# Splitting and projecting the head of a cross-attention and expert kernel slice by slice, with the query behind six passes of V

### What is the reference?

```python
def layer(x, context):                 # x 100x512, context 361x512 on each core
    xn = layernorm(x)
    q = xn @ Wq.T                      # 32 heads of 16
    k, v = deinterleave(context @ Wk_rows.T, context @ Wv_rows.T)
    q, k = rmsnorm(q), rmsnorm(k)      # per head
    x = x + softmax(q @ k.T * 16 ** -0.5) @ v
    h = layernorm(x)
    s = softmax(h @ gate_w.T); cw = top 6 of 16, others 0
    return x + sum(cw[:, e] * (silu(h @ w_gate[e].T) * (h @ w_up[e].T)) @ w_down[e].T for e in range(16))
```

### What was edited?

The context and key-weight load goes first (its slice 0 in two parts), then x, half of the value weights, the query weights and the other half. Splits are made per slice. Key tile 0 keeps only slice 0 in float32 and uses passes for the rest. x is transposed behind the first V passes, and the query's product stands behind six passes of V. The rsqrt of the query is a batch of its own. The query's transposes go to two banks, and its two masked copies are shared by ScalarE and VectorE. Units 3 to 9 are loaded in quarters with new waits, unit 7 no longer waits for the scores, and the subtraction of units 3 and 4 moves one place later on VectorE.

```diff
--- before.py
+++ after.py
@@ -64,14 +64,16 @@
...
-    BATCHES = [range(0, 4)]
+    BATCHES = [range(0, 3), range(3, 4)]
...
+    HI_CASES = [(0, 0), (1, 0), (0, 1)]
...
+    IN_SLICES = range(RAW_Q, FIRST_LATER)
...
+        ck_first = sem("ck_first")
...
-            eng.wait_ge(raw_in[raw_index(u)], 16 * sum(raw_index(n) == raw_index(u) for n in range(u + 1)))
+            eng.wait_ge(raw_in[raw_index(u)], 16 * sum(KT if n in IN_SLICES else 1 for n in range(u + 1) if raw_index(n) == raw_index(u)))
...
+        def turned_query(i):
+            bank = (turning(ITEMS.index(("q", 0))), q_bank)[i]
+            return bank[:, 0:KT // 2 * P].rearrange("p (k t) -> p k t", k=KT // 2)[:, :, 0:N]
...
+            first = D + MT[0][1]
+            sp.dma_start(ck[:, 0, 0:first], ck_in[:, 0, 0:first]).then_inc(ck_first, 16)
+            sp.dma_start(ck[:, 0, first:CW], ck_in[:, 0, first:CW]).then_inc(ck_landed[0], 16)
+            for k in range(1, KT):
+                sp.dma_start(ck[:, k, :], ck_in[:, k, :]).then_inc(ck_landed[k], 16)
             sp.dma_start(x_sb[:, :], x_in).then_inc(head_in, 16)
-            for k in range(KT):
-                sp.dma_start(ck[:, k, :], ck_in[:, k, :]).then_inc(ck_landed[k], 16)
+            halves = [slice(i * KT // 2, (i + 1) * KT // 2) for i in range(2)]
+            sp.dma_start(w_v[:, halves[0], :], w_qv[1][:, halves[0], :]).then_inc(wv_in[0], 16)
             for i in range(2):
-                ks = slice(i * KT // 2, (i + 1) * KT // 2)
-                sp.dma_start(w_q[:, ks, :], w_qv[0][:, ks, :]).then_inc(wq_in[i], 16)
-            for i in range(2):
-                ks = slice(i * KT // 2, (i + 1) * KT // 2)
-                sp.dma_start(w_v[:, ks, :], w_qv[1][:, ks, :]).then_inc(wv_in[i], 16)
+                sp.dma_start(w_q[:, halves[i], :], w_qv[0][:, halves[i], :]).then_inc(wq_in[i], 16)
+            sp.dma_start(w_v[:, halves[1], :], w_qv[1][:, halves[1], :]).then_inc(wv_in[1], 16)
...
-                if u == RAW:
-                    sp.wait_ge(scores_done, STEPS)
                 if before is not None:
                     sp.wait_ge(lo_made, before + 1)
@@ -320,13 +327,25 @@
                     sp.wait_ge(scores_done, STEPS)
                 elif i == RAW_V:
-                    sp.wait_ge(wv_lo_made, 2)
+                    sp.wait_ge(wv_lo_made, KT)
                 elif i == RAW_Q:
                     sp.wait_ge(kq_done, ITEMS.index(("q", 0)) + 1)
                 elif i >= RAW_CK:
                     sp.wait_ge(kq_done, len(ITEMS))
-                    sp.wait_ge(c_lo_made, 2)
-                sp.dma_start(raw[i][:, :, :], w_moe[3 * j + which]).then_inc(raw_in[i], 16)
+                    sp.wait_ge(c_lo_made, KT)
+                if u == 1:
+                    sp.wait_ge(wq_in[1], 16)
+                elif u == 2:
+                    sp.wait_ge(wv_in[1], 16)
+                elif RAW_CK <= u < FIRST_LATER:
+                    wait_raw(sp, u - 2)
+                if u in IN_SLICES:
+                    for k in range(KT):
+                        sp.dma_start(raw[i][:, k, :], w_moe[3 * j + which, :, k, :]).then_inc(raw_in[i], 16)
+                else:
+                    sp.dma_start(raw[i][:, :, :], w_moe[3 * j + which]).then_inc(raw_in[i], 16)
...
@@ -399,8 +418,7 @@
...
                 for e in range(RH):
-                    last = nc.scalar.activation(q_t[:, :, e, :], turning(p)[:, :].rearrange("p (k t) -> p k t", k=KT)[:, :, 0:N],
-                                                ACT.Copy, scale=parity[:, e:e + 1])
+                    last = nc.scalar.activation(q_t[:, 0:KT // 2, e, :], turned_query(0), ACT.Copy, scale=parity[:, e:e + 1])
                 last.then_inc(q_t_made, 1)
...
-            def key_weights_hi(i):
-                ks = slice(i * KT // 2, (i + 1) * KT // 2)
-                for k in range(i * KT // 2, (i + 1) * KT // 2):
-                    sc.wait_ge(ck_landed[k], 16)
-                nc.scalar.activation(wk_parts[0][:, ks, :], ck[:, ks, 0:D], ACT.Copy).then_inc(wk_hi_made, 1)
...
+            def key_weights_hi(k):
+                sc.wait_ge(ck_first if k == 0 else ck_landed[k], 16)
+                nc.scalar.activation(wk_parts[0][:, k, :], ck[:, k, 0:D], ACT.Copy).then_inc(wk_hi_made, 1)
...
+            key_weights_hi(0)
+            context_hi(0)
+            for k in range(1, KT):
+                context_hi(k)
+                key_weights_hi(k)
+            value_weights_hi(0)
+            squares(0)
+            value_weights_hi(1)
+            squares(1)
             sc.wait_ge(xt_done, 1)
-            nc.scalar.activation(xt[:, :, :].rearrange("p k t -> p (k t)"), v0_bank[:, 0:KT * N], ACT.Copy).then_inc(xt_made, 1)
-            context_hi(0)
-            key_weights_hi(0)
-            context_hi(1)
-            key_weights_hi(1)
-            squares(0)
-            squares(1)
+            nc.scalar.activation(xt[:, :, :].rearrange("p k t -> p (k t)"), tr_bank[0][:, 0:KT * N], ACT.Copy).then_inc(xt_made, 1)
             squares(2)
-            value_weights_hi(0)
-            value_weights_hi(1)
+            value_weights_hi(2)
+            rsqrt_guess(0)
+            value_weights_hi(3)
             squares(3)
-            rsqrt_guess(0)
+            rsqrt_guess(1)
             keys_turned(0)
+            copy_v(1)
             query_turned()
-            copy_v(1)
...
+            def query_turned():
+                p = ITEMS.index(("q", 0))
+                dve.wait_ge(tr_done, N_ORDER.index(p) + 1)
+                dve.wait_ge(parity_made, 1)
+                for e in range(RH):
+                    last = nc.vector.tensor_scalar(q_t[:, KT // 2:KT, e, :], turned_query(1), parity[:, e:e + 1], None, ALU.mult)
+                last.then_inc(q_t_made, 1)
...
-            def key_weights_lo(i):
-                ks = slice(i * KT // 2, (i + 1) * KT // 2)
-                dve.wait_ge(wk_hi_made, i + 1)
-                nc.vector.tensor_tensor(wk_parts[1][:, ks, :], ck[:, ks, 0:D], wk_parts[0][:, ks, :].bitcast(F32),
+            def key_weights_lo(k):
+                dve.wait_ge(wk_hi_made, k + 1)
+                nc.vector.tensor_tensor(wk_parts[1][:, k, :], ck[:, k, 0:D], wk_parts[0][:, k, :].bitcast(F32),
                                         ALU.subtract).then_inc(wk_lo_made, 1)
...
             nc.vector.memset(warm[:, :], 0.0).then_inc(warm_made, 1)
             nc.vector.memset(carrier[:, :], 0.0)
+            dve.wait_ge(id_made, 2)
+            nc.vector.tensor_reduce(parity[:, :], id32.rearrange("p (r e d) -> p e r d", e=RH, d=HD), AX.XY, ALU.add).then_inc(parity_made, 1)
+            key_weights_lo(0)
+            context_lo(0)
+            for k in range(1, KT):
+                context_lo(k)
+                key_weights_lo(k)
+            value_weights_lo(0)
...
             sums(0)
             sums(1)
             sums(2)
-            value_weights_lo(0)
             value_weights_lo(1)
-            sums(3)
             newton_steps(0)
             normed(0)
+            value_weights_lo(2)
+            sums(3)
+            value_weights_lo(3)
+            newton_steps(1)
             normed(3)
             normed(1)
+            query_turned()
...
             split_lo(0)
@@ -633,7 +663,6 @@
             split_hi(2)
...
-            split_lo(3)
...
-            split_lo(4)
+            split_lo(3)
...
-            ahead = 5
+            ahead = 4
...
             def project_first_keys():
-                t = 0
-                for k in range(KT):
-                    pe.wait_ge(ck_landed[k], 16)
-                    last = nc.tensor.matmul(projected(0), ck[:, k, D:D + MT[t][1]], ck[:, k, 0:D], start=(k == 0), stop=(k == KT - 1))
-                last.then_inc(kq_done, 1)
-            def project_k(t, ks):
-                p = ITEMS.index(("k", t))
-                r0, rows = MT[t]
-                for k in ks:
-                    pe.wait_ge(c_lo_made, 2 * k // KT + 1)
-                    pe.wait_ge(wk_lo_made, 2 * k // KT + 1)
-                    for n, (a, b) in enumerate(CASES):
-                        last = nc.tensor.matmul(projected(p), c_parts[a][:, k, r0:r0 + rows], wk_parts[b][:, k, :],
-                                                start=(k == 0 and n == 0), stop=(k == KT - 1 and n == 2))
-                if ks[-1] == KT - 1:
-                    last.then_inc(kq_done, 1)
+                pe.wait_ge(ck_first, 16)
+                nc.tensor.matmul(projected(0), ck[:, 0, D:D + MT[0][1]], ck[:, 0, 0:D], start=True, stop=False)
+            def project_keys(k):
+                def product(t, n):
+                    a, b = HI_CASES[n]
+                    r0, rows = MT[t]
+                    return nc.tensor.matmul(projected(ITEMS.index(("k", t))), c_parts[a][:, k, r0:r0 + rows], wk_parts[b][:, k, :],
+                                            start=(k == 0 and n == 0), stop=(k == KT - 1 and n == 2))
+                ts = range(1 if k == 0 else 0, MTS)
```

(112 more changed lines are left out.)

### Where does the old version spend its time?

How to read it: one execution, slowest core, us unless ns; L and a number is a source line. 1 busy time by engine, 2 the same in 40 slices (tenths; PEclk the granted TensorE clock), 3 DMA queues, 4 the chain that set the end, 5 groups by cost and what they waited for, 6 DMA issues and landing times.

```text
span 147.0 us, 2230 instructions; the slowest of 8 cores (145.4 to 147.0 us)
## 1 busy us (share of the span) xinstructions
PE 137.8 (94%) x865; PEld 96.1 (65%) x865; DVE 117.7 (80%) x141; ACT 93.2 (63%) x95; POOL 2.0 (1%) x18
## 2 busy tenths in 40 slices
PE   0997999999898999999999999999999999999992
PEld 0514747766674777777777777777777777777781
DVE  0436377999988699989989899898989989798341
ACT  4146162486888799859767695977778785931110
POOL 3000000000000100000000000000000000000000
PEclk9999999999999999999999999999999999999999
DMA  4999999999507999999999999999999999400001
GB/s 96 205 312 299 325 351 326 330 355 341 203 0 256 292 290 310 314 319 363 339 321 348 343 339 343 352 341 334 328 346 346 341 350 328 198 0 4 0 0 56
DMA packets 6387, 39.11 MB, mean 266 GB/s; under 512 B 830, under 2 KB 1030, under 8 KB 2154
## 3 DMA queue, kind: packets, MB, share of 16 engines
q1 hardware_dynamic: 6378, 38.98, 80.3%
HBM read 38.77 MB, written 0.20 MB: 265 GB/s over the span
## 4 chain that ended last, share of the span: by engine, by line
PE 86%; DMA 7%; issue 2%; ACT 2%; DVE 1%; SPq 1%
PE g_bank L916 21%; PE u_bank L916 21%; PE y_bank L937 19%; DMA ck<-in_ck 7%; PE v_bank L774 6%; PE k_bank L760 4%; PE s_bank L801 3%; PE at_bank L927 3%; PE q_bank L743 2%; PE acc_bank L820 2%; ACT probs L424 1%; PE lg_bank L966 1%; PE g_bank L966 1%; SPq L303 1%; PE k_bank L750 1%
## 5 line engine op out<-in xcount | busy, mean ns | idle before, releaser
L528 DVE TENSOR_TENSOR w_lo<-raw,w_hi 128x2048 fp32r<-128x2048 f32 x33 | 74.6, 2284 | 0.1
L379 ACT ACTIVATE w_hi<-raw 128x2048 fp32r<-128x2048 f32 x29 | 55.3, 1918 | 9.5 <-DMA raw<-in_w_moe 6.9
L937 PE MATMUL y_bank<-w_hi,a_hi 128*100 128x512 f32 x40 | 15.8, 395 | 0.0
L937 PE MATMUL y_bank<-w_hi,a_lo 128*100 128x512 f32 x40 | 15.7, 394 | 0.0
L937 PE MATMUL y_bank<-w_lo,a_hi 128*100 128x512 f32 x40 | 15.7, 392 | 0.0
L498 ACT ACTIVATE a_hi<-at_bank 128x400 fp32r<-128x400 f32 x11 | 5.5, 504 | 15.7 <-PE at_bank L927 15.6
L916 PE MATMUL u_bank<-w_hi,h_hi 128*100 128x512 f32 x44 | 14.3, 407 | 0.0
L916 PE MATMUL g_bank<-w_hi,h_hi 128*100 128x512 f32 x44 | 13.9, 396 | 0.1
L916 PE MATMUL u_bank<-w_hi,h_lo 128*100 128x512 f32 x44 | 13.8, 394 | 0.0
L916 PE MATMUL g_bank<-w_lo,h_hi 128*100 128x512 f32 x44 | 13.8, 394 | 0.0
L916 PE MATMUL u_bank<-w_lo,h_hi 128*100 128x512 f32 x44 | 13.7, 393 | 0.0
(11 more groups left out here) (139 smaller groups left out, 176.7 us busy)
## 6 DMA issues: line engine op xcount, KB each, us to landing
raw<-in_w_moe SPq DMA_DIRECT2D x33, 1024.0 KB, 16.6
ck<-in_ck SPq DMA_DIRECT2D x4, 448.0 KB, 7.5
w_q<-in_w_qv SPq DMA_DIRECT2D x2, 512.0 KB, 11.5
w_v<-in_w_qv SPq DMA_DIRECT2D x2, 512.0 KB, 13.3
x_sb<-in_x SPq DMA_DIRECT2D x1, 200.0 KB
out<-x SPq DMA_DIRECT2D x2, 100.0 KB
gate_w<-in_gate SPq DMA_DIRECT2D x1, 32.0 KB, 13.5
```

The source lines that it names most:

```text
L379: nc.scalar.activation(part(u, 0)[:, :, :], raw[raw_index(u)][:, :, :], ACT.Copy).then_inc(hi_made, 1)
L528: nc.vector.tensor_tensor(part(u, 1)[:, :, :], raw[raw_index(u)][:, :, :], part(u, 0)[:, :, :].bitcast(F32), ALU.subtract).then_inc(lo_mad ...
L937: last = nc.tensor.matmul(y_bank[0:N, :], a_parts[j % 2][a][:, f, :], part(u, b)[:, f, :], start=(j == 0 and f == 0 and n == 0), stop=(j = ...
```

### How long did it take before?

| | |
|---|---|
| time, median of 3 | 149.29 us |
| profiled execution, its time | 148.75 us |
| its span (slowest core) | 147.0 us |
| spans of the 8 cores | 145.4 to 147.0 us |
| TensorE busy | 137.8 us (94%) |
| VectorE busy | 117.7 us (80%) |
| ScalarE busy | 93.2 us (63%) |
| bytes moved, mean rate | 39.11 MB, 266 GB/s |
| chain that ended last | PE 86%, DMA 7%, issue 2%, ACT 2% |

### What was expected?

TensorE was taken as the bound in the head after 12.17 us and in the experts' loop. The keys' 4.4 us gain, less 0.9 and 0.5 us, was taken to leave about 3.1: 146.2 us, range 144.9 to 148.2.

### Did it help?

New time over old: 1.0303, so slower.

The change made the kernel slower. The changed kernel's undisturbed runs took 153.29 and 154.63 us; the kernel before took 149.46 us (median of 4, 148.94 to 149.85). The ratio is 1.0303, 95% interval 1.0208 to 1.0399; forecast was 146.2 us. The lines of "after" come from a second run of the same kernel (152.49 us, span 150.7 us, against a median of 148.19 us for the kernel before on that chip).

The account below looks back on a forecast made before the run.

Parts of the forecast that it names:

- The keys finish earlier by splitting and multiplying slice by slice: Head: passes run as soon as each slice is split, so the keys finish near 14.5 us instead of 18.9, gaining 4.4.
- The first scores start 3.5 us earlier: End of the head: scores start near 25.8 us instead of 29.33, and everything behind shifts with them.
- V's passes would cover the later landing of the query weights: Head: V's six passes on TensorE cover the query weights' later landing; no time charged.
- the smaller terms: Head, time given back: 0.9 us for x's transposes behind its landing, 0.5 us for V's passes before the second scores.
- the 0.5 us charged for more V passes ahead of the second scores: Before the second scores: V's tile 2 has three more passes, where ScalarE is about to become the limit; costs 0.5 us.
- the 3.1 used: Whole kernel: about 3.1 us of gain remain after the head's gain and the time given back.
- Loads no longer held until the last scores run further ahead, at no cost: Expert loads: no longer held until the last scores, they run further ahead; no time charged.
- The experts' loop keeps its length: Experts' loop: length unchanged, as VectorE's moved subtraction (2.3 us) fits beside TensorE's 80.00 us against 73.77.
- The rival named in the forecast: Query's chain holds scores until 30 us, then TensorE waits once for VectorE's subtraction: 151 us; slower by over 0.5%, chance 0.06.

### Why was the prediction wrong?

The main cause of the slowdown is that expert loads now fill the queues near 41 us, where an instruction packet that TensorE goes on behind has to pass. TensorE stood still for 2.71 us on the slowest core and then ran at the 1.2 GHz level; from first scores to experts that core took 22.89 us instead of 18.33. In the kernel before, lifting the one wait that used to empty the queues, with nothing else changed, took the median from 148.19 to 151.82 us (ratio 1.0254), and the packet came 13.0 to 14.1 us after the first scores instead of 10.1 to 10.8. With the whole old load schedule in the changed kernel and one more unit held until the last scores, which empties the queues for sure, this stage came down to 18.16 to 18.19 us on seven of eight cores.

A second cause, nearly as dear, is late loads in the experts' loop: four cores without the longest standstill reached 149.8 to 150.4 us against the slowest core's 150.7. In the run that emptied the queues for sure the held loads came late in turn, the loop took up to 101.9 us, and the kernel still took 1.0190 of the time before.

- **The keys finish earlier by splitting and multiplying slice by slice: right, with a smaller gain.** Forecast 14.5 us instead of 18.9, a gain of 4.4. The first product behind the keys started at 14.4 to 15.9 us, 15.0 on the mean of the eight cores, where the kernel before started its next product at 18.1 on the mean: 3.0 us.
- **The first scores start 3.5 us earlier: the first step that failed.** The forecast counted TensorE's work and said that V's passes would cover the later landing of the query weights. The first scores came 0.3 us earlier on the mean of the eight cores (28.3 against 28.7 us). The first step of the keys' inverse roots, the guess, now stands on ScalarE behind a split of the second half of the value weights, which landed at 19.30 us on the slowest core. On each of the eight cores the first scores came 8.9 us after this landing (18.3 to 19.9 us). No run moved the guess to show the gain without it. From that guess to the end of the query's norm ScalarE and VectorE need 6.6 us: two Newton batches with two splits between them. Before, one batch took 3.7 us. What bounds the head had moved off TensorE, so the time saved there did not shorten it. Of the smaller terms, the 0.5 us charged for more V passes ahead of the second scores did not show: without a standstill the stage behind the first scores took 18.16 us against 18.33. The terms themselves add up to 3.0 us, not the 3.1 used.
- **Loads no longer held until the last scores run further ahead, at no cost: the step that turned the sign.** They did not run ahead: in quarters and with more waits they moved 213 GB/s at 26 to 38 us on the slowest core, against 337 before. And the idle queues had been useful: one packet of 0.02 MB on instruction queue 8 came at 38.3 to 39.4 us before and at 39.2 to 41.5 us after, and TensorE stood still until 2.3 to 3.1 us after the packet had begun. The Trainium skill, page "Runtime: NRT & Kernel Launch", section "Instruction fetch mechanics", says that an engine's instructions are refilled in 16 KiB blocks over a DMA queue of its own and that crossing a block is "mostly hidden"; the trace agrees with the size (the packet has 0.02 MB), and on these cores the crossing was not hidden. The Trainium skill, page "DMA: Bandwidth & Descriptors", section "Issuing engines are not separate DMA queues", says that DMAs which the scalar, sync or gpsimd engine starts run on the same 16 DMA engines and interleave. That an instruction packet is held up by data loads as well is what the 1.0254 of the run with only the wait lifted shows, and the some 3 us by which the packet came later in it.
- **The experts' loop keeps its length: wrong on half of the cores.** It took 99.6 to 100.0 us on four and 101.5 to 102.6 us on four, against 99.2 to 99.3. The forecast looked at the engines' busy time and left the loads' own path out. The last expert unit landed at 130.5 to 131.3 us on the four late cores and at 126.8 to 128.8 on the others; before, at 124.9 to 128.0. On the late cores the span ended 19.2 to 19.3 us after that landing, and in the kernel before 18.6 to 21.0 us after it, so there too some cores had next to no room: my estimate from these numbers is that a head 3 us shorter would have run into the loads unless they came earlier as well.
- **What makes the loads late: in part open.** Quarters alone in the kernel before made the loop up to 101.4 us and cut the loads' rate at 26 to 38 us from 324 to 347 GB/s to 251 to 293. With whole units and the wait back, the changed kernel's loop took 99.4 to 99.6 us on all cores; with the quarters kept and only the wait back it took up to 100.4, behind a standstill that gave the loads time. The added waits slow the loads too: with whole units and the wait for the last scores back, the loads at 26 to 38 us moved 262 to 308 GB/s with the added waits and 341 to 347 without. The 0.2 to 0.3 us that stay even with whole units may be VectorE's new order, which no run took back.
- **Whether all the rest is explained: open.** With the whole old load schedule and the new head the kernel still took 1.0166. The trace shows a standstill of 0.5 to 1.3 us on five cores. The standstill sits three transposes (some 0.4 us) earlier in the changed kernel than in the kernel before with the wait lifted, and the packet came up to 12.0 us after the first scores instead of 10.8. The head starts the scores at 27.9 to 29.6 us there, again 8.9 us after the value weights' landing on every core. Two of its three runs took 151.1 and 151.2 us, and the trace is of the third, at 149.93 us. That TensorE is the engine behind queue 8 was inferred from the times of the packet and of the restart, not read from a label.
- **The rival named in the forecast** (the query's chain and VectorE one unit less ahead, 151 us) had half of the mechanism: the chain of norms did eat the head's gain, but it held the scores until 27.2 to 28.8 us and not 30, and TensorE's waits in the loop led back to a landed load and not to VectorE's order. The loss came from elsewhere.

### What carries over to other kernels?

When a wait on loads looks idle, look at what else uses the queues in that gap: an empty stretch may be what lets an engine's instructions through. Where an engine of a long unrolled program stands still and the profile names nothing that it waited for, look for an instruction packet 2 to 3 us earlier and try a pause in the bulk loads there. Weigh it against the loads' own path: here the pause removed the standstill and cost up to 2.6 us at the end. And when the engine that bounds a stage gets less work, follow the other engines' work in its own order before counting the gain: here one norm stood behind one late weight.

### What did the runs show of the hardware?

- TensorE went on 1.2 to 1.6 us after a packet of instruction queue 8 (16,384 bytes) had ended, on 37 cores of five traces; the packet itself took 0.9 to 1.8 us. With full load queues the packet began up to 14.1 us after the first scores, with empty ones 9.1 to 9.3 us on seven of eight cores.
- The granted clock fell to its 0.50 level during or within 1.5 us after 15 of 20 standstills of 1.6 to 3.0 us in these traces, and at none of the shorter ones. On the slowest core this cost 4.56 - 2.71 = 1.85 us on top of the standstill, where 4.56 is 22.89 - 18.33. On cores whose clock did not fall, the stage was longer than the same head's without a standstill by the standstill and 0.1 to 0.2 us; on those where it fell, by 0.7 to 2.0 us more than the standstill.
- Quarters of a unit, with rows of 2 KB a partition instead of 8 KB, moved 251 to 293 GB/s on the eight cores at 26 to 38 us where whole units moved 324 to 347, in the kernel before with nothing else changed.
